# Relative attention with scores kept in a ring in SBUF, and the output projected in the same stage

### What does this kernel compute?

```python
def _L1_attn_ref(x, mask, W_qk, W_v, W_out, b_out, conv):
    ...
    dots = jnp.einsum('bhid,bhjd->bhij', q, k) * SCALE
    seq = jnp.arange(n)
    dist = jnp.clip(seq[None, :] - seq[:, None], -MAX_POS, MAX_POS) + MAX_POS   # MAX_POS = 10
    bias = conv[:, dist]
    attn = jax.nn.softmax(dots + bias[None], axis=-1)
    out = jnp.einsum('bhij,bhjd->bhid', attn, v)
    out = out.transpose(0, 2, 1, 3).reshape(b, n, h * dv)
    return out @ W_out + b_out
...
x = x + _L1_attn_ref(xn, ...) + _L1_ffn_ref(xn, ...)
```

### Which lines change?

The attention stage is written anew. A unit is now two heads and 512 queries (32 units), of eight steps of two key tiles. The scores are made once, in float32 with keys on the partitions, and ScalarE copies them from PSUM into a ring of 12 slots in SBUF. VectorE keeps an elementwise maximum over the steps of a unit; TensorE turns it, VectorE reduces it, and TensorE and ScalarE spread it over the partitions. Ten steps after a slot was filled, VectorE subtracts the maxima there, ScalarE takes the exponential in place, and TensorE multiplies it with the values and, in the neighbouring columns, with ones, which gives the totals. Reciprocals are taken by a logarithm and an exponential with one correction step. Each unit is projected with its heads' rows of the output weights and added to X. The tables of the bias for queries on the partitions are no longer made, and the last stage, the output projection, is gone.

```diff
--- before.py
+++ after.py
@@
-STEP0, NSTEP = 12, 28
+STEP0, NSTEP = 1, 6
...
-def bias_operands(nc, c, conv, EXT, BQ, BK, TO, BH, BM, FARS):
+def bias_operands(nc, c, conv, EXT, BK, TO, FARS):
...
-            sp.dma_start(BH.rearrange("h t k -> t h k"), wide[:, 0].rearrange("t h j k -> t h (j k)")).then_inc(stored, 16)
-            sp.dma_start(BM.rearrange("h t k -> t h k"), wide[:, 1].rearrange("t h j k -> t h (j k)")).then_inc(stored, 16)
...
-            sp.dma_start(BQ.rearrange("h p w -> p h w"), band[:, 0]).then_inc(stored, 16)
-            sp.dma_start(BK.rearrange("h p w -> p h w"), band[:, 1]).then_inc(stored, 16)
+            sp.dma_start(BK.rearrange("h p w -> p h w"), band[:]).then_inc(stored, 16)
...
-def relative_attention(nc, c, QA1, KA1, V1, BQ, BK, TO, BH, BM, FARS, Y1):
...
+def relative_attention(nc, c, QA1, KA1, V1, BK, TO, FARS, X, w_out, b_out):
+    NB, T, NH, DQ, DV, D = 2, 2048, 8, 64, 32, 256
     NT = T // P
+    NHP = NH // 2
+    PAIRS = NT // 2
+    NU = NB * NHP * 4
+    NI = NU * PAIRS
+    RING, LAG = 12, 10
+    XR, NX = 12, 6
...
+        ring = sb("a1_ring", [P, RING, 2, 2 * CHUNK])
+        m = sb("a1_m", [P, 2, 2 * CHUNK])
+        top = sb("a1_top", [P, 8])
+        shift = sb("a1_shift", [P, 2, 2 * CHUNK])
...
+        t_ps = ps("a1_t_ps", [P, 2, 2 * CHUNK])
+        turn_ps = ps("a1_turn_ps", [P, 2 * CHUNK])
         pv_ps = ps("a1_pv_ps", [P, 2, CHUNK])
...
+        def units_at(i, offset):
+            u, rest = divmod(i - offset, PAIRS)
+            return [u] if rest == 0 and 0 <= u < NU else []
...
+            pool.memset(total[:], 1.0).then_inc(filled, 1)
...
+            pool.tensor_tensor(X[:], X[:], bias_row[:].rearrange("p (a n) -> p a n", a=1).broadcast_to([P, NB * NT, D]), ALU.add).then_inc(biased, 1)
         @block.scalar
         def _(act):
+            def copy_scores(i, s):
+                act.wait_ge(t_ready[s], i + 1)
+                if s == 0:
+                    after(act, pv_done, i - RING + 1)
+                act.activation(ring[:, i % RING, s], t_ps[:, s], ACT.Copy).then_inc(t_copied[s], 1)
+            def copy_shift(u):
+                act.wait_ge(shift_spread, u + 1)
+                after(act, shifted, PAIRS * (u - 1))
+                act.activation(shift[:, u % 2], turn_ps[:], ACT.Copy).then_inc(shift_copied, 1)
+            def exponential(k):
+                act.wait_ge(shifted, k + 1)
+                act.activation(ring[:, k % RING], ring[:, k % RING], ACT.Exp).then_inc(exp_done, 1)
+            def invert_totals(u):
+                if u == 0:
+                    act.wait_ge(filled, 4)
+                act.wait_ge(pv_done, PAIRS * (u + 1))
+                after(act, y_set, u)
+                for h in range(2):
+                    act.activation(total[64 * h:64 * h + 32], pv_ps[64 * h + 32:64 * h + 64, u % 2], ACT.Copy).then_inc(total_copied, 1)
+                act.wait_ge(total_copied, 2 * u + 2)
+                act.activation(recip[:], total[:], ACT.Ln).then_inc(log_done, 1)
+                act.wait_ge(log_done, u + 1)
+                act.activation(recip[:], recip[:], ACT.Exp, scale=-1.0).then_inc(recip_set, 1)
+            for i in range(NI + 24):
+                if i < NI:
+                    copy_scores(i, 0)
+                    copy_scores(i, 1)
+                for u in units_at(i, 9):
+                    copy_shift(u)
+                if 0 <= i - LAG < NI:
+                    exponential(i - LAG)
+                for u in units_at(i, 19):
+                    invert_totals(u)
         @block.tensor
         def _(pe):
+            def scores(i, s):
+                u, j = divmod(i, PAIRS)
+                g, p, q4, J = group(u), heads(u), u % 4, 2 * j + s
+                if j == 0 and s == 0:
+                    pe.wait_ge(q_loaded[u % 2], (u // 2 + 1) * 16)
+                    if q4 == 0:
+                        pe.wait_ge(k_loaded[g % 2], (g // 2 + 1) * 16)
+                after(pe, t_copied[s], i)
+                near = list(pieces(J * P - BAND, J * P + P + BAND, q4 * CHUNK, (q4 + 1) * CHUNK))
+                out = lambda h, a=0, b=CHUNK: t_ps[:, s, h * CHUNK + a:h * CHUNK + b]
+                for h in range(2):
+                    pe.matmul(out(h), kg[own(h), g % 2, J * P:(J + 1) * P], qg[own(h), u % 2, :], start=True, stop=False)
+                for h in range(2):
+                    for lo, hi in near:
+                        off, q0 = J * P - BAND, q4 * CHUNK
+                        pe.matmul(out(h, lo - q0, hi - q0), c.ident[:], bk[:, 2 * p + h, lo - off:hi - off], start=False, stop=False)
+                for h in range(2):
+                    r, step = row(2 * p + h), min(max(J - 4 * q4, -1), 4) + 1
+                    last = pe.matmul(out(h), xk[r:r + XR, (2 * p + h) // 4, step, :], xq[r:r + XR, :], start=False, stop=True)
+                last.then_inc(t_ready[s], 1)
+            def turn_maxima(u):
+                pe.wait_ge(m_steps, PAIRS * (u + 1))
+                after(pe, x_added, u - 1)
+                for n in range(8):
+                    last = pe.transpose(turn_ps[:, n * P:(n + 1) * P], m[:, 0, n * P:(n + 1) * P], c.ident[:])
+                last.then_inc(m_turned, 1)
+            def spread_shift(u):
+                pe.wait_ge(m_reduced, u + 1)
+                for n in range(8):
+                    last = pe.matmul(turn_ps[:, n * P:(n + 1) * P], top[:, n:n + 1].broadcast_to([P, P]), c.ident[:], start=True, stop=True)
+                last.then_inc(shift_spread, 1)
+            def product(k):
+                u, j = divmod(k, PAIRS)
+                g = group(u)
+                pe.wait_ge(exp_done, k + 1)
+                if j == 0:
+                    after(pe, y_set, u - 1)
+                    pe.wait_ge(v_loaded[g % 2], (g // 2 + 1) * 16)
+                for s in range(2):
+                    for h in range(2):
+                        for r, weights in ((64 * h, vg[:, g % 2, 2 * j + s, h, :]), (64 * h + 32, c.ones[:, 0:32])):
+                            last = pe.matmul(pv_ps[r:r + 32, u % 2, :], weights, ring[:, k % RING, s, h * CHUNK:(h + 1) * CHUNK],
+                                             start=(j == 0 and s == 0), stop=(j == PAIRS - 1 and s == 1), tile_position=(0, r))
+                last.then_inc(pv_done, 1)
+            def project(u):
+                if u == 0:
+                    pe.wait_ge(w_loaded, 32)
+                pe.wait_ge(y_set, u + 1)
+                after(pe, shift_copied, min(u + 2, NU))
+                for t in range(4):
+                    last = pe.matmul(turn_ps[:, t * D:(t + 1) * D], yT[:, t * P:(t + 1) * P], wo[:, heads(u), :], start=True, stop=True)
+                last.then_inc(o_ready, 1)
             pe.wait_ge(far_wide, 1)
+            pe.wait_ge(fixed_loaded, 13 * 16)
+            for i in range(NI + 24):
+                if i < NI:
+                    scores(i, 0)
+                    scores(i, 1)
+                for u in units_at(i, 8):
+                    turn_maxima(u)
+                for u in units_at(i, 9):
+                    spread_shift(u)
+                for u in units_at(i, 21):
+                    project(u)
+                if 0 <= i - LAG - 1 < NI:
+                    product(i - LAG - 1)
         @block.vector
         def _(dve):
+            def maximum(i):
+                u, j = divmod(i, PAIRS)
+                if j == 0:
+                    return
+                for s in range(2):
+                    dve.wait_ge(t_copied[s], i + 1)
+                if j == 1:
+                    after(dve, m_turned, u)
+                    after(dve, m_steps, PAIRS * u)
+                    dve.tensor_tensor(m[:], ring[:, (i - 1) % RING], ring[:, i % RING], ALU.max).then_inc(m_steps, 1)
+                else:
+                    dve.wait_ge(m_steps, PAIRS * u + j - 1)
+                    dve.tensor_tensor(m[:], m[:], ring[:, i % RING], ALU.max).then_inc(m_steps, 1)
+                if j == PAIRS - 1:
+                    dve.wait_ge(m_steps, PAIRS * u + PAIRS - 1)
+                    dve.tensor_tensor(m[:, 0], m[:, 0], m[:, 1], ALU.max).then_inc(m_steps, 1)
+            def reduce_maxima(u):
+                dve.wait_ge(m_turned, u + 1)
+                after(dve, shift_spread, u)
+                dve.tensor_reduce(top[:], turn_ps[:].rearrange("p (n k) -> p n k", k=P), AX.X, ALU.max).then_inc(m_reduced, 1)
+            def subtract_shift(k):
+                u = k // PAIRS
+                dve.wait_ge(shift_copied, u + 1)
+                over = shift[:, u % 2].rearrange("p (a q) -> p a q", a=1).broadcast_to([P, 2, 2 * CHUNK])
+                dve.tensor_tensor(ring[:, k % RING], ring[:, k % RING], over, ALU.subtract).then_inc(shifted, 1)
+            def normalize(u):
+                dve.wait_ge(recip_set, u + 1)
+                dve.tensor_tensor(fix[:], total[:], recip[:], ALU.mult).then_inc(fixed, 1)
+                dve.wait_ge(fixed, 2 * u + 1)
```

(157 more changed lines are left out.)

329 lines of the change are left out of this document (19 added, 310 removed).

### Where does the old version spend its time?

One profiled execution on the slowest core, in us unless ns is written; L12 is line 12 of the kernel. 1 busy time (PEld: TensorE's weight loads), 2 busy tenths in 40 slices (PEclk: granted clock), 3 DMA queues, 4 the chain that ended last, 5 costly groups with the idle time before them and its releaser, 6 DMA issues. The chain is left out here.

```text
span 5943.7 us, 67193 instructions
## 1 busy us (share of the span) xinstructions
PE 4107.9 (69%) x18153; PEld 1765.3 (30%) x18153; DVE 3108.9 (52%) x7188; ACT 2505.4 (42%) x2841; POOL 2947.8 (50%) x1823
## 2 busy tenths in 40 slices
PE   4335556356542777867778756869988977889986
PEld 2223334244330222212222243223333323333333
DVE  4327768578774667746677422044454416445430
ACT  1015547257461556764567622323233332343332
POOL 0035547266453556764567701106656663565665
PEclk9667777678765678876788878989999998999998
DMA  4621221221223333213332024120000001000001
GB/s 173 226 111 64 77 84 55 103 82 57 78 74 95 87 88 86 58 32 80 87 98 56 27 98 159 38 64 6 6 12 12 6 27 38 10 13 6 6 8 61
DMA packets 245221, 378.23 MB, mean 64 GB/s; under 512 B 37324, under 2 KB 185004, under 8 KB 234620
## 3 DMA queue, kind: packets, MB, share of 16 engines
q1 hardware_dynamic: 220796, 261.63, 14.9%
q0 software_dynamic: 21472, 111.80, 5.3%
q10 hardware_dynamic: 2592, 0.59, 0.0%
HBM read 236.69 MB, written 136.67 MB: 63 GB/s over the span
## 5 line engine op out<-in xcount | busy, mean ns | idle before, releaser
L1879 POOL TENSOR_TENSOR a_total<-a_total,a_probs 128x2048 f32<-128x2048 f32 x240 | 1101.5, 4589 | 560.2 <-ACT a_probs L1923 554.3
L1132 POOL TENSOR_TENSOR a_probs<-a_probs,a_FFT 128x1536 f32<-128x1536 f32 (+1 forms) x320 | 944.9, 2966 | 595.2 <-ACT a_probs L1210 594.9
L2071 DVE TENSOR_REDUCE a_part_max<-a_max_ps 128x1 f32<-128x512 f32 x1024 | 678.2, 689 | 617.1 <-PE a_max_ps L1965 321.1
L1923 ACT ACTIVATE a_probs<-a_t_ps 128x1024 f32<-128x1024 f32 x512 | 495.8, 1020 | 1071.3 <-PE a_t_ps L1989 985.0
L1339 DVE CUSTOM_DVE_ANT_0 a_trash<-a_max_ps,a_FF 128x512 f32<-128x512 f32 (+3 forms) x1280 | 734.0, 608 | 257.3 <-PE a_max_ps L1249 234.5
L1249 PE MATMUL a_max_ps<-a_kg,a_qg 96*128 96x512 bf16 (+3 forms) x1280 | 478.1, 416 | 275.2 <-DVE a_part_max L1339 158.2
L1983 PE MATMUL a_t_ps<-a_qg,a_kg 64*128 64x512 f32 x2048 | 538.1, 646 | 52.2 <-ACT a_probs L1923 41.3
L1231 ACT ACTIVATE a_probs<-a_probs 128x2048 f32<-128x2048 f32 (+1 forms) x320 | 525.2, 1650 | 76.0 <-POOL a_probs L1132 48.8
L1210 ACT ACTIVATE a_probs<-a_t_ps 128x1536 f32<-128x1536 f32 (+1 forms) x320 | 401.1, 1253 | 347.8 <-PE a_t_ps L1270 346.8
L1964 PE MATMUL a_max_ps<-a_ks,a_qs 128*128 128x512 bf16 x1024 | 402.0, 393 | 164.7 <-DVE a_part_max L2071 95.9
L1270 PE MATMUL a_t_ps<-a_qg,a_kg 99*128 99x512 bf16 (+3 forms) x1280 | 418.1, 422 | 92.7 <-DVE a_probs L1383 54.5
(11 more groups left out here) (297 smaller groups left out, 5901.3 us busy)
## 6 DMA issues: line engine op xcount, KB each, us to landing
a_FFT<-FFK SPq DMA_DIRECT2D x56, 256.0 KB, 2.7
a_qg<-QS SPq DMA_DIRECT2D x32, 384.0 KB, 8.5
a_kg<-KS SPq DMA_DIRECT2D x8, 1536.0 KB, 9.4
a_vg<-V SPq DMA_DIRECT2D x12, 1024.0 KB, 12.3
a_kg<-KS SPq DMA_DIRECT2D x8, 1152.0 KB, 7.6
XT<-l_ln_xt SPq DMA_DIRECT2D x16, 512.0 KB, 2.6
p_xt<-XT POOLq DMA_DIRECT2D x16, 512.0 KB, 4.6
V<-p_v SPq DMA_DIRECT2D x8, 1024.0 KB, 6.1
```

Source lines behind the costliest of these rows:

```text
L1132: pool.tensor_tensor(out, out, FFT[:, J:J + 1, c0:CHUNK].broadcast_to([P, GH - HELD, CHUNK - c0]), ALU.subtract).then_inc(t_added[1], 1)
L1879: pool.tensor_tensor(total[:], total[:], probs[:, J % 2], ALU.add).then_inc(added, 1)
L1923: act.activation(probs[:, J % 2, hs, :], t_ps[:, hs, :], ACT.Exp).then_inc(exp_done, 1)
L2071: dve.tensor_reduce(part_max[:, h * 4 + t, ch:ch + 1], max_ps[:, k % 2, :], AX.X, ALU.max).then_inc(max_done, 1)
```

### How long did it take before?

| | before |
|---|---|
| median of 3 runs | 5937.9 us (5930.27 to 5962.16) |
| profiled execution, its own time | 5945.23 us |
| its span | 5943.7 us |
| busy share: TensorE, VectorE, ScalarE, GpSimd | 69%, 52%, 42%, 50% |
| mean granted TensorE clock | 0.822 |

### What was expected?

TensorE was taken to limit the old stage, with TensorE, VectorE and ScalarE nearly level in the new one. The terms summed as 3886 + 20 + 1472 + 40 + 14 = 5,432 us; predicted 5,430 us, range 5,290 to 5,600 us.

### Did it help?

Change in run time: -7.5%.

The changed kernel took 5498.5 us (median of 4 runs, 5494.7 to 5502.3) against 5940.4 us before: a ratio of 0.9252, 95% interval 0.9225 to 0.9279, or 442 us less. The forecast was 5,430 us.

What follows compares the result with a forecast made beforehand.

Steps and rivals of the forecast that it cites:

- TensorE limits the old stage because it makes every score twice: Old attention stage: TensorE is the limit, busy 100 of a unit's 112 us, as every score is made twice.
- GpSimd's sums were not the limit: Old attention stage: TensorE is the limit; GpSimd's sums set the 4.5 us step in the last unit, which makes no maxima.
- the loop would take 32 x 46 = 1,472 us: New attention loop: 32 units of eight steps, 46 us allowed for each, 1,472 us in all.
- the terms around the loop: Outside the new loop: stage begins at 3886 us, start 20 us, filling and draining the ring 40, storing the output 14.
- TensorE's need in a unit: New loop: 4.62 us a step, 37 us a unit, plus 5 us for maxima and projecting: 42 us.
- 3.55 us a step: TensorE's busy time per 4.5 us step in the old kernel's last unit, taken as the base for new steps.
- 1.07 us for the products of ones: New loop: products of ones double the value products, 16.0 us over 15 steps, adding 1.07 us a step to TensorE.
- 5 us for turning, spreading and projecting: New unit: estimated TensorE time to turn and spread the maxima and to project, 5 us.
- The seam at a unit's end: End of each new unit: engines wait on each other there, so 46 us was allowed where TensorE needs 42 us.
- the three engines are nearly level and wait on each other at the seams: New unit: TensorE 42 us, VectorE about 40, ScalarE about 37; each waits on the others at a unit's seams.
- a step would overlap its engines rather than chain them: New loop: engines overlap; if chained, 256 x 9.7 us, kernel about 6,440 us; slower by over 0.5% had chance 0.03.

### Why was the prediction right, and where it was wrong?

The main cause of the gain is that the separate pass of the maxima is gone, in which TensorE made every score a first time and VectorE reduced it. With the maxima of the kernel before made over a quarter of the keys, and nothing else changed but a factor in the exponentials and how the tiles are spread over the steps, it took 5,400.7 us instead of 5,945.7 us: three quarters of that pass were worth about 545 us, more than the 442 us of the whole change. The change drops the whole pass and gives a part of the gain back in a longer loop: the work of one old unit takes 97.3 us in it, where the old unit took 114.7 us, and 80.7 us with three quarters of the pass gone. Of the 442 us, 70 us for the output projection and 26 us for the earlier start are read from the starts of stages in the two traces; no run changes them alone.

**That TensorE limits the old stage because it makes every score twice** was right in its effect and too simple in its cause. With all but the first product of each maxima tile left out, the kernel took only 166 us less: a group of three tiles held TensorE for 1.49 us instead of some 2 us, and in 0.57 us of them it waited for VectorE to free one of two PSUM buffers. The pass stood in TensorE's order between the steps, and either its products or its reductions could hold it. That GpSimd's sums were not the limit was right: with totals by products of ones and no sums on GpSimd, the old kernel took 6,084.8 us, 131 us more than before.

**That the loop would take 32 x 46 = 1,472 us** is the term that was mis-sized. A unit took 48.64 us, 1,556 us in all, 84 us more, while the terms around the loop came out some 22 us smaller than forecast; so the time was 5,498 us and not 5,430 us. The step that failed was TensorE's need in a unit: 3.55 us a step, carried over from the last unit of the kernel before, and 1.07 us for the products of ones made 4.62 us a step, and with 5 us for turning, spreading and projecting 42 us a unit. That was 3.7 us too little: TensorE's work in a unit was 45.70 us, measured with the table loads of the reciprocals left out, when TensorE was busy for 397.9 of 400 us. The seam at a unit's end, for which 4 us were allowed, cost 2.94 us, so the two errors cancelled in part, which was luck. The traces of before and after show most of what was missing. Four heads became two in a step, and products that use only a part of TensorE's rows ran four abreast before and two abreast now. This is the far-bias product (L1989) of four heads in the kernel before, between their scores and their value products,

```profile
5804.20 2.04 PE L1983 MATMUL a_t_ps<-a_qg,a_kg 64*128 64x512 f32 x8 [1.23 <-ACT a_probs L1923]
5806.18 0.39 PE L1989 MATMUL a_t_ps<-a_xq,a_xk 15*128 15x512 bf16 x4
5806.50 1.06 PE L2033 MATMUL a_pv_ps<-a_probs,a_vg 128*32 128x512 f32 x8
```

and (L1866) of two heads, made twice a step, in the kernel after:

```profile
4416.48 1.13 PE L1859 MATMUL a_t_ps<-a_qg,a_kg 64*128 64x512 f32 x4
4417.54 0.39 PE L1866 MATMUL a_t_ps<-a_xq,a_xk 12*128 12x512 bf16 x2
4417.86 0.62 PE L1892 MATMUL a_pv_ps<-a_ring,a_vg 128*32 128x512 f32 x1
...
4419.72 1.13 PE L1859 MATMUL a_t_ps<-a_qg,a_kg 64*128 64x512 f32 x4
```

Both take 0.32 us up to the start of the next product. So a step has 0.64 us of them instead of 0.32, 2.56 us a unit and 82 us over 256 steps. The Trainium skill says in "TensorE: Matmul & The Clock Gate", section "Part 3: Packing small matmuls — row/col tiling", that small products placed on distinct groups of rows run concurrently; the two traces agree, since four took the 0.32 us of two. With half of these products left out, 82 us of TensorE's time, the kernel after took 41 us less (5,468.3 us); the other half came back as idle time and as a granted clock of 0.95 instead of 0.98.

The same rows show three smaller terms. The scores (L1983 and L1859) take 1.98 us for four heads before and 2 x 1.06 us after, 0.14 us a step more. The 3.55 us had been TensorE's busy time in a stretch divided by fifteen steps, but that stretch holds the scores of fourteen only (28 exponentials, two a step), which is 0.15 us a step too little. Against that, the values with the ones take 1.86 us a step where twice 1.07 us was reckoned, 0.28 us less. With the far bias these come to 0.33 us a step, 2.6 us of the 3.7 us a unit; the rest was not traced.

**That the three engines are nearly level and wait on each other at the seams** was right for ScalarE and wrong for VectorE. With VectorE's running maximum halved the time did not change (5,504.8 us, ratio 0.9254 against 0.9252). With the two table loads at each unit's end (2 x 1.28 us) taken from ScalarE, the kernel took 5,396.9 us, 105 us less, and a unit of the loop 2.94 us less: ScalarE copies no scores while it makes the reciprocals, and TensorE, with two slots for scores in PSUM, stood still for 2.2 us a unit on average before the loads were taken away.

**The terms around the loop** were close. The stage began at 3880 us where 3886 were forecast, its first scores were copied 19 us later (20), the loop's filling and draining took 25 us (40), the store of the output 14 us (14), and the output projection's 70 us went. **That a step would overlap its engines rather than chain them**, on which the forecast of a gain rested, held: VectorE's 39 us and ScalarE's 37 us a unit (322 and 304 of 400 us) lay beside TensorE's 46 us.

### What carries over to other kernels?

When a pass that only prepares (here, row maxima) shares an engine's queue with the main loop, price it by the longer of its products and the reductions that they feed, and compare a unit with it to a unit without: 114.7 against 72 us stood in the trace before. When a loop is cut into smaller groups, price again every product that uses a part of the rows, for it may have been running beside its neighbours. Look at what a short non-loop operation on a copying engine does to the engine that it feeds: two table loads of 1.28 us on ScalarE once a unit cost 105 us in all, more than the 82 us that they last.

### What did the runs show of the hardware?

- In the kernel after, the logarithm and the exponential that turn a unit's totals into reciprocals each have a table load of 1.28 us ahead of them, 32 of either. The Trainium skill lists in "ScalarE: Activation LUTs", section "Table sets: the hidden batching unit", a set that holds both functions and counts one load for the pair; this trace shows two a unit.
- Behind a gap of 2.72 us at the end of one unit (up to 4431.73 us), TensorE's granted clock was 0.50 in one slice of 2 us and 0.65 in the next; behind a gap of the same length at the end of the next unit (up to 4484.49 us) it was 1.00. This pair comes back every four units, 194.6 us apart: four score products take 1.86 us from 4237.17, 4431.73 and 4626.30 us, and 1.13 us from 4289.93, 4484.49 and 4679.05 us. With the table loads and so the gaps gone, the clock was 1.00 in each stretch of 400 us from 4200 to 5400 us. The Trainium skill says in "TensorE: Matmul & The Clock Gate", section "What's actually happening", that idle time brings the clock to 1.2 GHz and activity releases it; the traces agree in that, and do not show why one of two equal gaps had no effect.
